# One-hot of ranks by a five-row matmul and ScalarE, merged attribute matmuls, and the difference to the maximum on TensorE

## What was changed

Ranks are no longer broadcast and compared on VectorE. Three rows (rank, and the high and low part of its square, in bfloat16) are loaded onto a tile whose other two rows are ones; a matmul with a constant five-row matrix gives (rank - slot)^2, and ScalarE makes the one-hot as Relu(1 - that). With it `one_hot` moves from VectorE's list to ScalarE's, behind `weights`. In the second pass the four attribute matmuls of a product become one of 512 columns, the row transposes become plain matmuls that add to it, and the order on TensorE and VectorE is changed. In the fourth and fifth pass the difference U - score is made by TensorE in PSUM (identity times U plus minus identity times score) in place of VectorE. Some banks that were double are single.

```diff
+            def ranks(x):
+                pe.wait_ge(SEM[e, "loads_here", x.r], 16 * LOADS_OF[kind] * (x.v + 1))
+                if past(x.g, 1):
+                    pe.wait_ge(SEM[e, "one_hot"], x.g)
+                pe.matmul(bank(RANK_BANK), rank_of[:, :], rank_rows[:, x.r, :], start=True, stop=True).then_inc(
+                    SEM[e, "ranks"], 1)
...
             def with_attributes(out, x, at):
+                pe.matmul(out, We_kv[:, at:at + D], ea_parts[:, x.r, :], start=True, stop=False)
                 for j in range(CH):
-                    o = out[:, j * P:(j + 1) * P]
-                    pe.matmul(o, rows_in[:, x.r, j, at:at + D], w("ident"), start=True, stop=False, is_transpose=True)
-                    mm = pe.matmul(o, We_kv[:, at:at + D], ea_parts[:, x.r, j * P:(j + 1) * P], start=False,
-                                   stop=True)
+                    mm = pe.matmul(out[:, j * P:(j + 1) * P], rows_in[:, x.r, j, at:at + D], w("ident"), start=False,
+                                   stop=j == CH - 1)
...
+            def differences(x):                      # TensorE, fourth and fifth pass
+                g, s = x.g, x.s
+                pe.wait_ge(SEM[e, "u"], g + 1)
+                if x.r == 0:
+                    pe.wait_ge(SEM[e, "u_head"], x.v + 1)
+                if past(g, 1):
+                    pe.wait_ge(SEM[e, "clipped"], 2 * g)
+                pe.matmul(bank(X_BANK), w("ident"), U_EX[x.r], start=True, stop=False)
+                pe.matmul(bank(X_BANK), w("iota"), score[:, s, :], start=False, stop=True).then_inc(SEM[e, "x"], 1)
...
                 if kind == "attn":                   # TensorE's body of group g
                     if below(g, GROUPS - 2):
                         queries(x.by(2))
+                    if more:
+                        heads(x.by(1))
+                    if below(g, GROUPS - 2):
                         keys(x.by(2))
                     if more:
-                        heads(x.by(1))
                         values(x.by(1))
+                    if below(g, GROUPS - 3):
+                        ranks(x.by(3))
                 if kind == "gat" and more:
                     keys(x.by(1))
+                if kind == "gat" and below(g, GROUPS - 2):
+                    ranks(x.by(2))
+                if kind == "gat":
+                    differences(x)
                 if kind == "gat" and past(g, 1):
                     turn_max(x.by(-1))
-                if kind == "gat" and more:
-                    values(x.by(1))
+                if kind == "gat":
+                    values(x)
...
                 running_max(x)                       # VectorE's body of group g
-                if kind == "attn" and below(g, GROUPS - 1):
-                    product(x.by(1))
-                elif past(g, 1):
-                    weighted(x.by(-1))
-                differences(x)
-                if kind == "attn" and below(g, GROUPS - 1) and past(g, 1):
-                    weighted(x.by(-1))
+                if past(g, 1):
+                    weighted(x.by(-1))
+                if kind != "gat":
+                    differences(x)
+                if kind == "attn" and below(g, GROUPS - 1):
+                    product(x.by(1))
                 if past(g, 1):
                     scans(x.by(-1))
-                if kind == "gat" and below(g, GROUPS - 2):
-                    hot(x.by(2))
-                if kind == "attn" and below(g, GROUPS - 3):
-                    hot(x.by(3))
...
+            def hot(x):                              # ScalarE
+                g, s = x.g, x.s
+                act.wait_ge(SEM[e, "ranks"], g + 1)
+                if past(g, 2):
+                    act.wait_ge(SEM[e, "q_ready"], g - 1)
+                nc.scalar.activation(one_hot[:, s, :], bank(RANK_BANK), ACT.Relu, bias=w("ones", 0, 1),
+                                     scale=-1.0).then_inc(SEM[e, "one_hot"], 1)
...
                 if kind != "sum":                    # ScalarE's body of group g, behind copy_q(g + 1)
                     weights(x)
+                if kind == "gat" and below(g, GROUPS - 2):
+                    hot(x.by(2))
+                if kind == "attn" and below(g, GROUPS - 3):
+                    hot(x.by(3))
```

More of the change, by code:

```diff
@@ L136 @@
         ("w.hi", 1), ("w.rest", 1), ("w.mid", 1), ("w.rest2", 1), ("w.lo", 1), ("w.a", 1), ("w.b", 1), ("w.c", 1),
-        ("g.bias", 2),
+        ("r.square", 1), ("r.pieces", 3), ("r.high", 1), ("r.add1", 1),
+        ("r.low", 1), ("r.add2", 1), ("r.col", 1), ("r.out", 1), ("g.minus", 1), ("g.bias", 2),
         ("s.part", 2), ("s.before_part", 1), ("s.group", 1), ("s.half", 1), ("s.even", 1), ("s.next_group", 1),
@@ L183 @@
 FLAT = EDGE_D * EP // P
+K_RANK = 5
 class Group:
@@ L211, in dram @@
             return nc.dram_tensor(name, shape, dt, kind="Internal").ap()
-        marks_d = dram("marks_d", [GROUPS * 2 * GE], BF16)
+        flags_d = dram("flags_d", [EP], BF16)
+        ranks_d = dram("ranks_d", [3, EP], BF16)
         keep_d = dram("keep_d", [EP], BF16)
@@ L259, in gnn @@
         cen = sb("cen", [P, P])
-        deg_row = sb("deg_row", [TILES, P])
         groups_i = sb("groups_i", [1, 4, len(PARTS)], I32)
@@ L274, in gnn @@
         rows_in = sb("rows_in", [P, RING, CH, MAXROW])
-        marks_b = sb("marks_b", [P, RING, 2 * GE], BF16)
+        flag_b = sb("flag_b", [P, RING, GE], BF16)
+        rank_rows = sb("rank_rows", [K_RANK, RING, GE], BF16)
+        rank_of = sb("rank_of", [K_RANK, P], BF16)
         one_row = sb("one_row", [1, P], BF16)
-        rank_b, flag_b = marks_b[:, :, 0:GE], marks_b[:, :, GE:]
         ea = S1[:, 0:RING * GE].rearrange("p (r e) -> p r e", r=RING)
@@ L307, in gnn @@
         V_BANK, Q_BANK, A_BANK, FLAG_BANK = 0, 3, 4, 2
-        K_BANKS = {"attn": (2, 7), "gat": (2, 2)}
+        K_BANK, RANK_BANK, X_BANK = 2, 7, 1
         OUT_BANK = {"sum": 5, "attn": 5, "soft": 5, "gat": 3}
@@ L321, in gnn @@
         degrees_here = sem("degrees_here")
+        ranked = sem("ranked")
+        ranks_saved = sem("ranks_saved")
         out_saved = sem("out_saved")
@@ L331, in gnn @@
         SOFTMAX = ["scored", "u", "u_head", "x", "clipped", "weights", "pv", "den"]
-        QUERY = ["q_ready", "one_hot", "q_copied"]
+        QUERY = ["ranks", "q_ready", "one_hot", "q_copied"]
         USED = {"sum": [], "attn": ["k_ready", "product"] + QUERY + SOFTMAX, "soft": SOFTMAX,
                 "gat": QUERY + SOFTMAX + ["max_turned", "max_evac"]}
-        LOADS_OF = {"sum": 1, "attn": 1 + CH, "soft": 2, "gat": 1 + CH}
+        LOADS_OF = {"sum": 1, "attn": 2 + CH, "soft": 2, "gat": 2 + CH}
         for e in KINDS:
@@ L397, in gnn @@
         one_l = B[0:L, 4 * GE:5 * GE]
-        marks_l = one_hot[0:L, 0, :].bitcast(BF16)
+        square_l, high_l = (qx[0:L, k, :].bitcast(I32) for k in range(2))
+        low_l = prod[0:L, :].bitcast(I32)
+        high_row_l, low_row_l = (clip[0:L, 0, k * (GE // 2):(k + 1) * (GE // 2)].bitcast(BF16) for k in range(2))
         rank_l = one_hot[0:L, 0, 0:GE // 2].bitcast(BF16)
@@ L411, in gnn @@
         DEG_BANK = 7
+        deg_row = prod[0:TILES, 0:P]
         deg = sb("deg", [P, TILES])
@@ L430, in load_marks @@
             if kind == "soft":
-                sp.dma_start(flag_b[0:1, r, :], marks_d[bass.ds(g * (2 * GE) + GE, GE)].rearrange(
-                    "(o e) -> o e", o=1)).then_inc(here, 16)
-            else:
-                to, from_ = (flag_b[:, r, :], keep_d[bass.ds(g * GE, GE)]) if kind == "sum" else (
-                    marks_b[:, r, :], marks_d[bass.ds(g * (2 * GE), 2 * GE)])
-                sp.dma_start(to, from_.partition_broadcast(P)).then_inc(here, 16)
+                sp.dma_start(flag_b[0:1, r, :], flags_d[bass.ds(g * GE, GE)].rearrange("(o e) -> o e", o=1)).then_inc(
+                    here, 16)
+            else:
+                from_ = keep_d if kind == "sum" else flags_d
+                sp.dma_start(flag_b[:, r, :], from_[bass.ds(g * GE, GE)].partition_broadcast(P)).then_inc(here, 16)
+            if kind in ("attn", "gat"):
+                sp.dma_start(rank_rows[0:3, r, :], ranks_d[:, bass.ds(g * GE, GE)]).then_inc(here, 16)
         def load_ea(sp, x):
@@ L446, in first_loads @@
             if KINDS[e_before]["kind"] in ("attn", "gat"):
-                sp.wait_ge(SEM[e_before, "one_hot"], GROUPS)
+                sp.wait_ge(SEM[e_before, "ranks"], GROUPS)
             if e == "e2":
@@ L469, in body @@
                     if kind in ("attn", "gat"):
-                        sp.wait_ge(SEM[e, "one_hot"], before)
+                        sp.wait_ge(SEM[e, "ranks"], before)
                 if kind == "sum" or past(g, RING):
@@ L691, in keys @@
                 pe.wait_ge(SEM[e, "rows_here", x.r], 16 * CH * (x.v + 1))
-                if kind == "attn" and past(g, 2):
-                    pe.wait_ge(SEM[e, "product"], g - 1)
+                if kind == "attn" and past(g, 1):
```

(74 more changed lines are left out.)

## The computation

```python
# second pass: transformer convolution, 8 heads
k_j = k[src] + edge_attr @ We
alpha = einsum('ehc,ehc->eh', q[dst], k_j) / sqrt(C)
amax = segment_max(alpha, dst)
ex = exp(alpha - amax[dst]);  denom = segment_sum(ex, dst)
out = segment_sum((v[src] + edge_attr @ We) * (ex / denom[dst]), dst)
...
# fourth and fifth pass: graph attention, 2 heads
e = leaky_relu(a_s[s] + a_d[d], 0.2)
m = segment_max(e, d)
p = exp(e - m[d]);  denom = segment_sum(p, d)
out = segment_sum(h[s] * (p / denom[d]), d) + b
```

## Where the time went without the edit

| | before |
|---|---|
| time, median of 3 | 3426.01 us |
| profiled execution, its own time | 3428.24 us |
| its span | 3426.4 us |
| PE busy | 2316.4 us (68%) |
| VectorE busy | 2629.4 us (77%) |
| ScalarE busy | 1730.6 us (51%) |
| GpSimd busy | 2385.9 us (70%) |

### Profiler output for the unedited kernel

The page is one execution under the profiler, slowest core; times in us unless marked ns, Lnnn a source line. Parts: engine busy times, 40 slices in busy tenths (PEclk is TensorE's granted clock), DMA queues, the critical chain, the costliest instruction groups (busy, mean ns, idle before and its releaser), DMA issues.

```text
span 3426.4 us, 60551 instructions
## 1 busy us (share of the span) xinstructions
PE 2316.4 (68%) x13960; PEld 1823.3 (53%) x13960; DVE 2629.4 (77%) x3444; ACT 1730.6 (51%) x3341; POOL 2385.9 (70%) x2164
## 2 busy tenths in 40 slices
PE   2343446799999993866666646776677556766774
PEld 2333333466666661455555535666666556666663
DVE  4344344479999994288888866999999579999994
ACT  2111112556666662566766764666666246666662
POOL 6777773467777752177777757777777577777772
PEclk9999998889999996878777878999999689999997
DMA  7555552367888861156666636888888368888882
GB/s 253 127 128 129 126 128 71 96 184 229 232 232 233 230 195 43 38 172 185 194 185 183 189 124 176 223 224 221 224 222 224 104 190 224 221 223 222 224 213 50
DMA packets 651351, 607.42 MB, mean 177 GB/s; under 512 B 71170, under 2 KB 558014, under 8 KB 650758
## 3 DMA queue, kind: packets, MB, share of 16 engines
q0 software_dynamic: 88336, 220.66, 24.6%
q1 hardware_dynamic: 296006, 213.05, 23.7%
q10 hardware_dynamic: 266928, 172.84, 15.9%
HBM read 423.45 MB, written 183.01 MB: 177 GB/s over the span
## 4 chain that ended last, share of the span: by engine, by line
POOL 50%; PE 24%; issue 18%; DVE 3%; DMA 2%; ACT 2%; SPq 0%; POOLq 0%; DVEq 0%; ACTq 0%
POOL rows_in L545 47%; PE PS L683 5%; PE PS L684 4%; PE PS L728 3%; PE PS L745 3%; PE PS L553 3%; PE PS L676 3%; POOL R L527 2%; DMA rows_in<-e_table,src 1%; ACT L1640 1%; PE PS L1419 1%; PE PS L594 1%; POOL e_window L494 1%; PE PS L595 0%; DVE R L1466 0%
## 5 line engine op out<-in xcount | busy, mean ns | idle before, releaser
L545 POOL DMA_INDIRECT rows_in<-e_table,src x1568 | 1790.9, 1142 | 627.8 <-issue 449.0
L1174 ACT ACTIVATE rows_out<-PS 128x512 f32<-128x512 f32 x490 | 291.0, 594 | 598.6 <-PE PS L745 588.5
L1059 DVE TENSOR_TENSOR_SCAN den<-rw,den,pw 128x512 f32<-128x512 f32 x388 | 496.8, 1280 | 71.6 <-PE PS L745 71.1
L1059 DVE TENSOR_TENSOR_SCAN num<-rw,num,pv 128x512 f32<-128x512 f32 x388 | 490.9, 1265 | 0.0
L1151 ACT ACTIVATE clip<-xd 128x512 f32<-128x512 f32 x784 | 484.2, 618 | 5.6 <-DVE xd L1037 4.2
L545 POOL DMA_INDIRECT rows_in<-in_x,src x392 | 391.3, 998 | 128.9 <-issue 118.6
L705 PE MATMUL PS<-W,rows_in 128*128 128x128 f32 x784 | 239.6, 306 | 347.2 <-DMA rows_in<-e_table,src 245.4
L745 PE MATMUL PS<-W,num 128*128 128x128 f32 x1960 | 369.8, 321 | 40.6 <-ACT rows_out L1174 24.4
L976 DVE TENSOR_TENSOR_SCAN num<-marks_b,num,PS 128x512 f32<-128x512 bf16 x97 | 124.1, 1280 | 278.9 <-PE PS L745 278.9
L705 PEld LDWEIGHTS PS<-W,rows_in 128*128 128x128 f32 x784 | 119.3, 152 | 392.6 <-DVE one_hot L985 207.4
L745 PEld LDWEIGHTS PS<-W,num 128*128 128x128 f32 x1960 | 272.2, 166 | 81.5 <-issue 65.0
(11 more groups left out here) (293 smaller groups left out, 4894.5 us busy)
## 6 DMA issues: line engine op xcount, KB each, us to landing
marks_b<-marks_d SPq DMA_DIRECT2D x294, 256.0 KB
win<-e_window SPq DMA_DIRECT2D x1176, 64.0 KB
sums_d<-rows_out ACTq DMA_DIRECT2D x196, 268.0 KB
sums_d<-rows_out ACTq DMA_DIRECT2D x98, 512.0 KB, 2.8
sums_d<-rows_out ACTq DMA_DIRECT2D x98, 272.0 KB
sums_d<-rows_out ACTq DMA_DIRECT2D x98, 256.0 KB, 2.4
rows_in<-e_table,src POOLq DMA_INDIRECT x1568
S<-in_ea SPq DMA_DIRECT2D x98, 256.0 KB
```

The costliest lines, as they stand in the source:

```text
L545: pool.indirect_dma_start(rows_in[:, x.r, j, 0:k], None, table_d[e], bass.IndirectOffsetOnAxis(ap=src[:, c:c + 1], axis=0)).then_inc(SEM[e ...
L1059: nc.vector.tensor_tensor_scan(out[:, s, :], rw[:, s, :], x, init, ALU.mult, ALU.add).then_inc(SEM[e, n], 1)
L1174: nc.scalar.activation(rows_out[:, s, :, 0:D], bank(b).rearrange("p (c d) -> p c d", d=D), ACT.Copy).then_inc(SEM[e, "evac"], 1)
```

## Expected

The prediction took a TensorE-ScalarE loop of 6.9 us a group to bound passes four and five. It summed 3426 + 180 (loop) - 40 (pass two), plus a few us for rank rows, to about 3560 us, range 3480 to 3625.

## On the chip

New time over old: 1.0551, so slower.

The changed kernel takes 3622.21 us (median of 4 runs, 3620.31 to 3627.41) against 3428.86 us for the kernel before (median of 4, 3423.98 to 3453.13). The recorded ratio of the runs is 1.0551, 95% interval 1.05 to 1.0603; that of the medians is 1.0564. It is slower by 193 us. The profiled execution took 3627.41 us, with a span of 3625.5 us, 199.1 us longer than before. Of the span PE is now busy 2661.3 us (73%), VectorE 2429.6 (67%), ScalarE 1890.4 (52%), GpSimd 2341.0 (65%).

What follows compares the result with a forecast made beforehand.

Steps and rivals of the forecast that it cites:

- a loop closed by the order of the work: Passes four and five: scores, difference, activations and one-hot follow in series, 6.9 us a group, some 180 us over both passes.
- The terms of the loop: Passes four and five, per group: scores 1.4 us, rank matmul 0.3, difference matmuls about 2.1, activations 2.5, one-hot 0.6.
- Before, the one-hot was outside any such loop: Passes four and five before the change: VectorE made the one-hot two groups ahead; the new loop adds about 0.95 us a group.
- The step that was mis-sized: Pass two: VectorE sheds the one-hot, wide attribute matmuls replace small ones; gain 0.4 us of 5.99 a group, 40 us in all.
- The later start: Preparation of the rank rows: claimed to add a few us.
- The other side: Passes four and five: TensorE and ScalarE overlap better, about 5.5 us a group, end near 3300 us; chance of faster 0.12.

## Looking back

### Why the prediction was right, and which terms were off

**The main cause: a loop closed by the order of the work.** The prediction said that passes four and five would be ruled by a loop through two engines: the scores need their one-hot, ScalarE makes it behind four activations, these need the difference, and TensorE makes the difference behind the previous scores. This is what the changed kernel does. Its chain of waits goes round in 6.94 us a group, where 6.9 was summed from rows of the kernel before, and pass five takes 6.97 us a step instead of 5.96. Passes four and five lost 102 and 98 us, together all of the 193 us between the medians and some more. Moving the one-hot ahead of the activations, with every instruction kept, took the kernel from 3622 to 3393 us; moving it behind the store took it to 4150 us. What engines do did not change in these two, only the order.

**The terms of the loop** were nearly right one by one. Scores and rank matmul were put at 1.7 us and took 1.86; the difference at 2.1 and took 2.04 to ScalarE's start; activations and one-hot at 3.1 and took 3.04. The two fp32 matmuls of 512 columns alone are 1.93 us.

**"Before, the one-hot was outside any such loop"** held: in the kernel before, TensorE's scores waited for gathered rows. Busy shares mislead here. VectorE was busy 196 us of 200 and lost two of its instructions, which looks like a gain, and the prediction took VectorE for what set the step. GpSimd's list was full as well: four gathers of 1.183 us with 0.304 us between two are 5.95 us, the step before. With the one-hot ahead of the activations VectorE falls to 171 of 200 and the step still goes only from 5.96 to 5.76 us: TensorE is then busy 199 of 200, and four gathers take 5.77 us. With the difference left on VectorE and the one-hot on ScalarE behind the activations the kernel took 3372 us, 1.6% below the kernel before, so the one-hot's move was worth having. No run shows a gain from moving the difference: the run that kept it on TensorE, with the one-hot ahead, took 3393 us.

**The step that was mis-sized is pass two.** The prediction gave it 0.4 us a group, 40 us, for the one-hot off VectorE and the wider attribute matmuls. Pass two got 13.3 us shorter, and began 9.5 us later. Its steps did not get shorter at all: the first five groups took 46.0 us before and 32.2 after, the other 92 took 553.2 and 553.7, which is 6.01 and 6.02 us a group.

In these 92 groups the error was to count VectorE's relief where TensorE was busy all the time, and to leave the rank matmul out of TensorE's list. There a product of rows and attributes went from 1.62 us (four pairs of matmuls) to 1.41, saving 0.21 us twice a group; the rank matmul, priced at 0.3 us in passes four and five but at nothing here, took 0.31 back; the last 0.1 us does not show in the step. With the attribute matmuls put back alone pass two took 672.6 instead of 585.9 us, so TensorE's list does set it.

The 13.3 us of the first five groups go with TensorE's clock. The granted clock there was 0.59 in the kernel before and 0.97 in the changed kernel. With the attribute matmuls put back alone it was 0.67, and the five groups took 44.7 us. In the three other runs with the wide matmuls pass two took 585.6 to 585.8 us. So the wide matmuls brought this gain, in a way that the prediction did not name.

The later start, for which it said "a few us", has two parts in the trace. The first gather of pass two starts 4.6 us later (670.70 against 666.11 us). The rest follows from TensorE's order: three rank matmuls now stand at the head of its list, each waiting until the ranks and the windows of its group are loaded, so the first query matmuls start at 683.56 us instead of 672.63.

**The other side** was named as a pass at about 5.5 us a group and an end near 3300 us if the engines overlapped better than their order says. They did not; even with the one-hot ahead of the activations the step is 5.76 us. The measured time is within 3 us of the upper end of the range, 3625: the two passes lost 200 us, not 180, pass two gave back 13 us, not 40, and 12 us more went to the later start and the other stretches. The loop's size was right; that the range still held was close.

### What to carry to other kernels

When an instruction moves to another engine, place it in that engine's list and walk round the loop it closes: add up the durations of everything that must follow in turn until the same instruction of the next group can start, and compare with the present period. A step that depends on nothing late belongs ahead of the steps that wait; here two lines' order was worth 229 us. And relief for an engine is worth nothing in a stage where another is busy throughout: look for the term in that engine's list. Look at the pauses between its instructions too: GpSimd, busy 159 us of 200 before the change, had no wait in its list and set as long a step as VectorE.

### What the runs showed of the hardware that was not expected

A wait of TensorE could cost more than its length. In the changed kernel TensorE waited about 1 us a group for the one-hot, and its granted clock stayed at 1.00. With the one-hot behind the store it waited 2.4 to 2.6 us a group, and the mean granted clock from 2350 to 2550 us was 0.84. Behind one wait of 2.43 us it was 0.50, the level of 1.2 GHz, and the scores took 2.76 instead of 1.48 us; one group earlier, behind a wait of 2.44 us, it was 1.00 and the scores took 1.48. The Trainium skill, page "TensorE: Matmul & The Clock Gate", section "HAM oscillation — how this bites in real kernels", tells of a kernel whose waits bring the slow clock back at every tile. This trace agrees in part: the clock came down again and again, but not behind every wait.

The clock also fell without a wait. With the small attribute matmuls put back, TensorE shows no wait from 850 to 1150 us of pass two, and the mean granted clock from 850 to 1050 us was still 0.92. The kernel before, with the same small matmuls in another order and without the rank matmul, held 1.00 there. No run here isolates why.

The gathers, which GpSimd starts, became shorter: from 2250 to 2550 us one took 1184 ns in the kernel before and 1101 ns after, with the same rows. VectorE's busy time alone does not explain it: with the difference back on VectorE, which was then busy 194 us of 200, one took 1096 ns, and with VectorE at 171 of 200 it took 1138. No run here isolates why.
